# Linear attention stage: values widened by a column of ones, so that denominators are the ninth numerator

## What was changed

A value tile is now 16 x 9 columns, the ninth of each head being one. The key columns become the ninth column block of each head in `kv`, so that `prod` is one instruction over 1,152 elements and `num` one reduction to 144 sums, of which every ninth is a denominator. The state is 144 columns, masked by one GpSimd instruction; the sum with `p_prev` is one instruction of 144 elements, and behind it 1e-6 is added to the denominators by a `tensor_scalar` of its own. `raw` grows from 129 to 144 columns.

```diff
-KV1 = H1 * DH1 * DH1
+M1 = DH1 + 1
+KV1 = H1 * M1 * DH1
+ST1 = H1 * M1
...
-                nc.gpsimd.tensor_tensor(state[:, 0:D], raw[:, 0:D], own_head[:, 0:D], ALU.mult).then_inc(S["state"], 1)
-                nc.gpsimd.tensor_tensor(state[:, D:D + H1], own_head[:, D:D + H1], raw[:, D:D + 1].broadcast_to([P, H1]), ALU.mult).then_inc(S["state"], 1)
+                nc.gpsimd.tensor_tensor(state[:, :], raw[:, :], own_head[:, :], ALU.mult).then_inc(S["state"], 1)
...
-                v = v1[t % 2][:, 0:D].rearrange("p (h m) -> p h m", h=H1)
-                nc.gpsimd.tensor_tensor(kv[t % 2][:, 0:KV1].rearrange("p (h m d) -> p h m d", h=H1, m=DH1),
+                v = v1[t % 2][:, :].rearrange("p (h m) -> p h m", h=H1)[:, :, 0:DH1]
+                nc.gpsimd.tensor_tensor(kv[t % 2][:, :].rearrange("p (h m d) -> p h m d", h=H1, m=M1)[:, :, 0:DH1, :],
...
-                nc.tensor.matmul(p_st[:, 0:D + 1], qk[t % 2][:, D:2 * D], v1[t % 2][:, :], start=(tb == 0),
+                nc.tensor.matmul(p_st[:, 0:ST1], qk[t % 2][:, D:2 * D], v1[t % 2][:, :], start=(tb == 0),
...
-                from_first(pe, "prod", 2 * n)
+                from_first(pe, "prod", n)
                 for a in range(3):
-                    z = min(512, KV1 + D - a * 512)
-                    mm = nc.tensor.matmul(p_cum[:, a, 0:z], c["tri"][:, :], kv[t % 2][:, a * 512:a * 512 + z],
+                    z = min(512, KV1 - a * 512)
+                    mm = nc.tensor.matmul(p_cum[:, a * 512:a * 512 + z], c["tri"][:, :], kv[t % 2][:, a * 512:a * 512 + z],
...
-                nc.scalar.copy(v1[t % 2][:, 0:D], p_qkv[:, 2 * D:3 * D]).then_inc(S["v"], 1)
-                nc.scalar.copy(kv[t % 2][:, KV1:KV1 + D], qk[t % 2][:, D:2 * D]).then_inc(S["kc"], 1)
+                nc.scalar.copy(v1[t % 2][:, :].rearrange("p (h m) -> p h m", h=H1)[:, :, 0:DH1],
+                               p_qkv[:, 2 * D:3 * D].rearrange("p (h m) -> p h m", h=H1)).then_inc(S["v"], 1)
+                nc.scalar.copy(kv[t % 2][:, :].rearrange("p (h m d) -> p h m d", h=H1, m=M1)[:, :, DH1, :],
+                               qk[t % 2][:, D:2 * D].rearrange("p (h d) -> p h d", h=H1)).then_inc(S["kc"], 1)
...
-                nc.vector.tensor_tensor(prod[:, KV1:KV1 + D], p_cum[:, 2, 0:D], qk[s][:, 0:D], ALU.mult).then_inc(S["prod"], 1)
-                for a in range(2):
-                    hs = slice(a * H1 // 2, (a + 1) * H1 // 2)
-                    last = nc.vector.tensor_tensor(prod[:, a * 512:(a + 1) * 512].rearrange("p (h m d) -> p h m d", d=DH1, m=DH1),
-                                                   p_cum[:, a, :].rearrange("p (h m d) -> p h m d", d=DH1, m=DH1),
-                                                   q[:, hs, :].unsqueeze(2).broadcast_to([P, H1 // 2, DH1, DH1]), ALU.mult)
-                last.then_inc(S["prod"], 1)
-                dve.wait_ge(S["prod"], 2 * n + 1)
-                nc.vector.tensor_reduce(den[:, :], prod[:, KV1:KV1 + D].rearrange("p (h d) -> p h d", h=H1), AX.X, ALU.add).then_inc(S["den"], 1)
-                dve.wait_ge(S["prod"], 2 * n + 2)
-                nc.vector.tensor_reduce(num[:, :].rearrange("p (h m) -> p h m", h=H1),
-                                        prod[:, 0:KV1].rearrange("p (h m d) -> p h m d", h=H1, d=DH1), AX.X, ALU.add).then_inc(S["num"], 1)
-                dve.wait_ge(S["den"], 3 * n + 1)
+                nc.vector.tensor_tensor(prod[:, :].rearrange("p (h m d) -> p h m d", h=H1, m=M1),
+                                        p_cum[:, 0:KV1].rearrange("p (h m d) -> p h m d", h=H1, m=M1),
+                                        q.unsqueeze(2).broadcast_to([P, H1, M1, DH1]), ALU.mult).then_inc(S["prod"], 1)
+                dve.wait_ge(S["prod"], n + 1)
+                nc.vector.tensor_reduce(num[:, :], prod[:, :].rearrange("p (c d) -> p c d", d=DH1), AX.X, ALU.add).then_inc(S["num"], 1)
                 if tb > 0:
                     dve.wait_ge(S["prev"], prevs(g[0], tb))
-                    nc.vector.scalar_tensor_tensor(out=den[:, :], in0=den[:, :], scalar=FEAT_EPS,
-                                                   in1=p_prev[:, D:D + H1], op0=ALU.add, op1=ALU.add).then_inc(S["den"], 1)
-                    dve.wait_ge(S["num"], n + 1)
-                    nc.vector.tensor_tensor(num[:, :], num[:, :], p_prev[:, 0:D], ALU.add)
+                    dve.wait_ge(S["num"], 2 * n + 1)
+                    nc.vector.tensor_tensor(num[:, :], num[:, :], p_prev[:, 0:ST1], ALU.add).then_inc(S["num"], 1)
                 else:
-                    nc.vector.tensor_scalar(den[:, :], den[:, :], FEAT_EPS, None, ALU.add).then_inc(S["den"], 1)
-                dve.wait_ge(S["den"], 3 * n + 2)
+                    dve.sem_inc(S["num"], 1)
+                two = num[:, :].rearrange("p (h m) -> p h m", h=H1)
+                dve.wait_ge(S["num"], 2 * n + 2)
+                nc.vector.tensor_scalar(den[:, :], two[:, :, DH1], FEAT_EPS, None, ALU.add).then_inc(S["den"], 1)
+                dve.wait_ge(S["den"], 2 * n + 1)
                 nc.vector.reciprocal(den[:, :], den[:, :]).then_inc(S["den"], 1)
-                dve.wait_ge(S["den"], 3 * n + 3)
+                dve.wait_ge(S["den"], 2 * n + 2)
                 if t == 0:
                     from_first(dve, "poT", number(g))
-                nc.vector.tensor_tensor(o[:, t, :].rearrange("p (h m) -> p h m", h=H1), num[:, :].rearrange("p (h m) -> p h m", h=H1),
+                nc.vector.tensor_tensor(o[:, t, :].rearrange("p (h m) -> p h m", h=H1), two[:, :, 0:DH1],
                                         den[:, :].unsqueeze(2).broadcast_to([P, H1, DH1]), ALU.mult).then_inc(S["o"], 1)
```

More of the change, by code:

```diff
@@ L1285, in linear @@
         qk = [sb(f"qk{i}", [P, 2 * D]) for i in range(2)]
-        v1 = [sb(f"v1_{i}", [P, D + 1]) for i in range(2)]
+        v1 = [sb(f"v1_{i}", [P, ST1]) for i in range(2)]
         qT = [sb(f"qT{i}", [P, P]) for i in range(2)]
[L1288 to L1292, removed]
+        kv = [sb(f"kv{i}", [P, KV1]) for i in range(2)]
+        raw, state = sb("raw", [P, ST1]), sb("state", [P, ST1])
+        own_head = sb("own_head", [P, ST1])
+        prod = sb("prod", [P, KV1])
+        num, den = sb("num", [P, ST1]), sb("den", [P, H1])
         o, oT = sb("o", [P, G, D]), sb("oT", [P, GT])
@@ L1297, in linear @@
         p_T, p_qkv = ps("p_T", [P, 512]), ps("p_qkv", [P, 512])
-        p_cum = ps("p_cum", [P, 3, 512])
+        p_cum = ps("p_cum", [P, 3 * 512])
         p_prev, p_st, p_y = ps("p_prev", [P, 512]), ps("p_st", [P, 512]), ps("p_y", [P, G, D])
@@ L1363, in masked @@
                                         pattern=[[DH1, H1], [0, reps]], channel_multiplier=-1).then_inc(S["mask"], 1)
-            masked(own_head[:, 0:D].rearrange("p (h m) -> p h m", h=H1), 0, DH1)
-            masked(own_head[:, D:D + H1].rearrange("p (h m) -> p h m", h=H1), 3, 1)
+            masked(own_head[:, :].rearrange("p (h m) -> p h m", h=H1), 0, M1)
             for i in range(2):
-                nc.gpsimd.memset(v1[i][:, D:D + 1], 1.0).then_inc(S["ones"], 1)
+                nc.gpsimd.memset(v1[i][:, :], 1.0).then_inc(S["ones"], 1)
             def take_slots(g):
@@ L1430, in iteration @@
                             gate(after(g, 2))
-            pool.wait_ge(S["mask"], 6)
+            pool.wait_ge(S["mask"], 3)
             pool.sem_inc(passed, 1)
@@ L1479, in earlier @@
                 pe.wait_ge(S["qT"], n + 1)
-                pe.wait_ge(S["state"], 2 * n)
+                pe.wait_ge(S["state"], n)
                 pe.wait_ge(S["o"], n)
-                nc.tensor.matmul(p_prev[:, 0:D + H1], qT[t % 2][:, :], state[:, :], start=True,
+                nc.tensor.matmul(p_prev[:, 0:ST1], qT[t % 2][:, :], state[:, :], start=True,
                                  stop=True).then_inc(S["prev"], 1)
@@ L1569, in keep_sums @@
                 act.wait_ge(S["st"], n + 1)
-                from_first(act, "state", 2 * n)
-                nc.scalar.copy(raw[:, :], p_st[:, 0:D + 1]).then_inc(S["raw"], 1)
+                from_first(act, "state", n)
+                nc.scalar.copy(raw[:, :], p_st[:, 0:ST1]).then_inc(S["raw"], 1)
             def keep_values(g, t):
```

## The computation

```python
q = _feature_map((x @ Wq.T).reshape(b, s, 16, 8)).transpose(0, 2, 1, 3)   # relu(t) + 1e-6
k = _feature_map((x @ Wk.T).reshape(b, s, 16, 8)).transpose(0, 2, 1, 3)
v = (x @ Wv.T).reshape(b, s, 16, 8).transpose(0, 2, 1, 3)
kv = jnp.einsum('bhsd,bhsm->bhsdm', k, v)
kv_cum = jnp.cumsum(kv, axis=2)
out = jnp.einsum('bhsd,bhsdm->bhsm', q, kv_cum)
k_cum = jnp.cumsum(k, axis=2)
z = 1.0 / (jnp.einsum('bhsd,bhsd->bhs', q, k_cum) + EPS)
out = out * z[..., None]
return out.transpose(0, 2, 1, 3).reshape(b, s, D_MODEL) @ Wo.T
```

## Where the time went without the edit

| what | value |
|---|---|
| median time of three runs | 2559.31 us |
| profiled execution, its time / its span | 2562.23 us / 2560.5 us |
| the linear stage, about | 1715 to 2155 us of the span |
| VectorE busy, 1750 to 1900 us / 1900 to 2100 us | 129.14 us / 167.85 us |
| GpSimd busy, the same stretches | 121.64 us / 159.34 us |
| TensorE busy, the same stretches | 105.65 us / 146.67 us |
| ScalarE busy, the same stretches | 61.99 us / 86.14 us |
| granted TensorE clock, the same stretches | 0.91 / 0.87 of full speed |

### Profiler output for the unedited kernel

One profiled execution on the slowest core, in us unless ns is written; L12 is line 12 of the kernel. 1 busy time (PEld: TensorE's weight loads), 2 busy tenths in 40 slices (PEclk: granted clock), 3 DMA queues, 4 the chain that ended last, 5 costly groups with the idle time before them and its releaser, 6 DMA issues. The chain is left out here.

```text
span 2560.5 us, 48839 instructions
## 1 busy us (share of the span) xinstructions
PE 1977.1 (77%) x12588; PEld 1073.0 (42%) x12588; DVE 1648.6 (64%) x4333; ACT 1046.6 (41%) x1646; POOL 1669.5 (65%) x1184
## 2 busy tenths in 40 slices
PE   7969999999999999999654539947777775202993
PEld 3323333333333333333344438833444443201882
DVE  7867777777777777777365644428888887520222
ACT  4524555555555555555332315523444444011431
POOL 3437888888888888888545543368788773054442
PEclk9868999999999999999865569968988888555996
DMA  6763222222222222221122223310000000012776
GB/s 193 251 210 106 66 66 66 64 65 59 61 64 66 66 66 64 65 62 56 44 75 78 85 90 126 125 54 20 19 18 21 20 17 1 21 52 77 215 214 191
DMA packets 184928, 209.82 MB, mean 82 GB/s; under 512 B 30224, under 2 KB 142864, under 8 KB 184848
## 3 DMA queue, kind: packets, MB, share of 16 engines
q1 hardware_dynamic: 162592, 177.63, 22.7%
q0 software_dynamic: 12800, 26.27, 3.1%
q10 hardware_dynamic: 9456, 5.11, 0.7%
HBM read 128.37 MB, written 80.00 MB: 81 GB/s over the span
## 5 line engine op out<-in xcount | busy, mean ns | idle before, releaser
L598 DVE TENSOR_REDUCE halfmax<-p_m 128x1 f32<-128x512 f32 x1024 | 665.5, 681 | 248.4 <-PE p_m L486 247.1
L467 POOL TENSOR_TENSOR sum_p<-sum_p,probs 128x1024 f32<-128x1024 f32 x320 | 754.6, 2358 | 40.7 <-ACT probs L593 20.8
L593 ACT ACTIVATE probs<-p_s 128x1024 f32<-128x1024 f32 x512 | 522.6, 1025 | 484.5 <-PE p_s L511 401.5
L486 PE MATMUL p_m<-ka,qa 128*128 128x512 bf16 x1024 | 397.3, 389 | 39.6 <-DVE halfmax L598 18.4
L510 PE MATMUL p_s<-qa,ka 128*128 128x512 bf16 x1024 | 391.7, 382 | 1.6 <-ACT probs L593 0.9
L511 PE MATMUL p_s<-qb,kb 66*128 66x512 bf16 x1024 | 391.1, 382 | 0.0
L518 PE MATMUL p_o<-probs,vh 128*32 128x256 f32 x4096 | 274.4, 386 | 0.0
L467 POOL TENSOR_TENSOR sum_p<-probs 128x1024 f32<-128x1024 f32 x64 | 150.2, 2347 | 137.8 <-ACT probs L593 137.8
L1470 PE MATMUL ln_p_cum<-ln_kv,c_tri 128*128 128x512 f32 (+1 forms) x384 | 172.2, 593 | 57.6 <-POOL ln_kv L1414 57.4
L1051 POOL DMA_INDIRECT xs<-r_xn,r_slot x128 | 123.8, 967 | 119.8 <-DVE r_slot L1015 83.4
L486 PEld LDWEIGHTS p_m<-ka,qa 128*128 128x128 bf16 x1024 | 99.6, 97 | 243.1 <-DVE halfmax L598 150.0
(11 more groups left out here) (273 smaller groups left out, 3094.5 us busy)
## 6 DMA issues: line engine op xcount, KB each, us to landing
e_w<-in_weights SPq DMA_DIRECT2D x40, 514.0 KB
qa<-q SPq DMA_DIRECT2D x128, 128.0 KB, 2.7
ka<-k SPq DMA_DIRECT2D x128, 128.0 KB, 2.7
e_xb<-xs SPq DMA_DIRECT2D x78, 128.0 KB, 2.0
ys<-e_y SPq DMA_DIRECT2D x78, 128.0 KB, 1.9
v<-pj_v SPq DMA_DIRECT2D x8, 1024.0 KB, 5.0
qb<-q SPq DMA_DIRECT2D x64, 128.0 KB, 2.8
kb<-k SPq DMA_DIRECT2D x64, 128.0 KB, 2.9
```

The costliest lines, as they stand in the source:

```text
L467: nc.gpsimd.tensor_tensor(sum_p[s % 2][:, :], (sum_p[s % 2] if n else probs[0])[:, :], probs[k][:, :], ALU.add).then_inc(sum_p_d, 1)
L486: nc.tensor.matmul(max_bank(s, n)[:, :], qa[s][:, (n // 2) * P:(n // 2 + 1) * P], ka[s][:, (n % 2) * HALF:(n % 2 + 1) * HALF], start=True, ...
L593: nc.scalar.activation(probs[k][:, :], p_s[k % 2][:, :], ACT.Exp, scale=SCALE).then_inc(probs_d, 1)
L598: nc.vector.reduce_max(halfmax[s % 2][:, n % 2, n // 2:n // 2 + 1], max_bank(s, n)[:, :], AX.X).then_inc(max_read, 1)
```

## Forecast, written ahead of the run

In the linear stage (440 us, 64 tiles) VectorE and GpSimd were both taken as near their limit, waiting in turn for each other. 8 us off for GpSimd and 5 us on for VectorE gave 2556 us, range 2544 to 2569 us.

## Measured

Change in run time: +0.14%.

The changed kernel took 2564.01 us (median of 42 runs) against 2560.99 us for the kernel before (42 runs): a ratio of 1.0014, 95% interval 1.0007 to 1.0021. It is slower by 0.14%, some 3.6 us, outside what chance explains; the forecast was 2556 us. (The ratios in this document are taken over all executions and are not quotients of the medians, which here are 3.0 us apart.) The profiled execution has a span of 2562.9 us (before: 2560.5 us).

A forecast was written before the change was run, and what follows sets the result against it.

The forecast's parts named there:

- the likeliest class: Whole kernel: time within 0.5% of the kernel before, chance 0.68; faster by over 0.5% had 0.19, slower 0.13.
- The chain's cost: VectorE behind the reduction: addition, epsilon, reciprocal and last product wait for one another, an estimated 0.8 us against 0.52 us.
- GpSimd: 8 us off: GpSimd's loop of state, outer products and sums: one mask instruction fewer saves some 0.19 us a tile, at most 12 us.
- VectorE's merged instructions: VectorE's product and reduction of 1,152 elements: 2.76 us in place of 2.81 us, almost nothing saved.
- VectorE: 5 us on: VectorE's work in a tile: net some 0.25 us more, 16 us if all counted, 5 us taken as partly hidden.
- a later start hid most of the longer chain: Last product of a tile: seems held up by GpSimd's outer products, so starting later hides part of the longer chain.
- the 16 us that the forecast had named as the most: VectorE in the linear stage: some 0.25 us more a tile, 16 us if all of it counted.
- The rival: VectorE's longer chain sets the pace in most tiles, nothing hidden: 16 us on, 3 off, 2572 us; chance of slower 0.13.

## Review

### Why the prediction was wrong

**The outcome and its cause.** The forecast was 2556 us, slightly faster; the changed kernel took 2564.01 us against 2560.99 us, a ratio of 1.0014 (1.0007 to 1.0021). The range of 2544 to 2569 us and the likeliest class, within 0.5%, did hold; the direction did not. The gain on GpSimd came about and VectorE's loss was larger. What turned the forecast gain into a loss is the new `tensor_scalar` that adds 1e-6 to the denominators: it reads and writes SBUF, and is held while GpSimd's elementwise instructions run. ("Held": it takes longer than elsewhere and ends with a GpSimd instruction. Below it is called the epsilon step.) With that instruction reading PSUM and nothing else altered, the kernel took 2558.19 us, ratio to before 0.9989 (0.9972 to 1.0006), and the stretch of the trace from the first product of sums to the last went from 442.3 to 433.2 us (before the change 434.1 us).

**The sum, in parts of the time before.** Masking the state with one GpSimd instruction, alone in the kernel before: -0.23%. From there, product and reduction merged as well: -0.10% more (0.9977 to 0.9967, intervals that overlap, so not distinct from nothing). Denominators going through the shared addition and then epsilon, unheld: +0.22%. The hold: +0.25%. Together +0.14%, which is what was measured. Each of the last three terms is a difference of two ratios whose intervals are 0.14 to 0.35% wide, so it is good to about 0.2%: the hold and the longer chain can't be ranked by size. The chain's cost was in the forecast, the hold was not. The hold rests besides on a pair of runs of the kernel before with a spare 16-element instruction, which differ in its one input: 1.0035 from SBUF and 1.0010 from PSUM, 0.25% again.

**GpSimd: 8 us off, right.** The prediction put 0.19 us saved a tile on the loop of state, outer products and sums, 12 us at most and 8 us likely. Alone in the kernel before, the one mask instruction gave 5.9 us (2 to 10 us by its interval), and with the state masked by two instructions the changed kernel was 0.38% slower, some 10 us. The mechanism and the size were right.

**VectorE's merged instructions: right.** It was said that product and reduction of 1,152 elements save almost nothing, 2.76 us in place of 2.81 us, since small instructions that don't depend on each other had overlapped. They measured 2.74 us.

**VectorE: 5 us on, wrong.** The prediction put the steps behind the reduction (addition, epsilon, reciprocal, last product) at an estimated 0.8 us until the last product starts, in place of 0.52 us, and took only the last product as one that GpSimd holds up. The step that failed is this term: it gave the epsilon step its own length. From the end of the reduction to the start of the last product the traces have 0.57 us before the change, 0.88 us with the epsilon step reading PSUM, and 1.25 us in the changed kernel (means of 64 tiles). Unheld, the chain was about as long as estimated, and what was built on it held too: a later start hid most of the longer chain, since with the epsilon step reading PSUM VectorE's whole part cost 0.12% (0.9977 to 0.9989, intervals that overlap), 3 us of the 16 us that the forecast had named as the most. With the hold it cost 0.37% (0.9977 to 1.0014), 9.5 us in place of 5.

The forecast had seen the last product of a tile end with GpSimd's outer products; in the trace it ended 0.15 us behind them (1910.05 and 1909.90), which alters nothing. But the stage goes through its tiles in groups of four, and at the fourth GpSimd's outer products (keys times values, 1.96 us) are followed at once by another large elementwise instruction, the gating product (1.90 us). There the epsilon step waited out the first, and the last product, now later, met the second. From the first product to the end of the last, such a tile took 3.97 us before the change, 5.66 us after it, and 4.14 us with the epsilon step reading PSUM (means over the 16 groups). From the start of such a tile's products to that of the next tile's it was 6.62 us after the change and 6.03 us with the epsilon step reading PSUM, which over the groups is nearly all of the 9.1 us between the two stretches. By a count over the timelines, 27 of the 64 epsilon steps end with the outer products, 21.7 us beyond their own length, and 10 with another GpSimd instruction, 4.6 us beyond it; 12 last products were held by the gating product, for 16.3 us, in place of 3 for 4.6 us.

**What softened it.** VectorE's busy time grew by 31.8 us, the time by 3: the wait for the sums over keys fell from 38.6 to 19.4 us, GpSimd's gain took its part, and part of the held time only changed its place. At the first place of a group the epsilon steps took 1.06 us on average, but the last products there, which had been held before the change for 11.7 us in all, no longer were: from the first product to the end of the last such a tile took 4.55 us before, 4.62 us after, and 4.79 us with the epsilon step reading PSUM. Over all 64 tiles the last products were no longer than before (0.58 and 0.57 us on average). Busy time that rises while the work hardly changes was here the sign of holds.

**The rival.** As the strongest way to a slower kernel the forecast named 2572 us, for a longer chain of which nothing is hidden. Its direction was right, with 3 us in place of 13; it too left the hold out.

The Trainium skill, "SBUF — State Buffer", section "SBUF: two separate sides", says that VectorE and GpSimd share a pair of ports as an exclusive lock, kept for the whole instruction, and that VectorE takes it in a 2-port mode or, against a GpSimd instruction that reads SBUF, with two SBUF inputs. The Trainium skill, "VectorE: DVE Perf Modes", section "Mode 2×_2P — use both read ports for one tensor", gives that mode to instructions such as `tensor_scalar` whose one tensor input and whose output lie in SBUF. The traces agree: the spare 16-element `tensor_scalar` took up to 1789 ns with an SBUF input and 174 to 176 ns with a PSUM input. That the ports are what holds it is the skill's account; the runs show that the place of the input decides.

### What to carry to other kernels

While GpSimd runs long elementwise instructions, count how many VectorE instructions in a chain are a `tensor_scalar` from SBUF to SBUF, or a `tensor_tensor` with two SBUF inputs; each can be held for the rest of a GpSimd instruction, whatever its own size, and two in a row can meet two GpSimd instructions. In these runs a 16-element step was free of this when it took an operand from PSUM. Look for such a step in the trace that you already have, also where it is rare: the kernel before had eight, with a median of 740 ns in place of 167 ns. Fusing many small independent instructions into one large dependent chain saves little where they overlapped; here the one mask instruction on the other engine was the only gain that stands clear of noise.

### What the runs showed that was not expected

- An instruction of 16 elements a partition, 174 ns alone, became 1789 ns; its input had a stride of 9 elements in the changed kernel and of one in the spare instruction, and both were held.
- `tensor_reduce` (1353 to 1354 ns) and `reciprocal` (252 to 254 ns) are never held in the changed kernel, though both go from SBUF to SBUF with one input, and 48 and 12 of the 64 started while a long elementwise GpSimd instruction ran. The product with two SBUF inputs ran 28 times over a GpSimd gather and was never more than 0.04 us longer for it. Of the epsilon steps 18 ran over a gather unheld, while 8 were lengthened until its end, by some 0.25 us each; why these 8, no run shows.
- At the end of a hold GpSimd's next instruction doesn't wait for the VectorE instruction that was held: the epsilon step ended at 1909.81, while the gating product had started at 1909.73. So it was in 24 of the 27 holds by the outer products. The last product of the tile, due 0.3 us later, is the one that pays where GpSimd's next instruction is the gating product.
